# Weights of a small transformer tower stored in HBM in blocks of 512 columns

## What was changed

The host stores the weights as blocks of 512 columns: the HBM tensor goes from 128 x 44,544 to 87 x 128 x 512, so that a block is 256 KB in one stretch and a row of a block 2048 bytes. A load reads the blocks of its piece and writes the same places of `w` as before. The number of transfers, their order, their bytes and all else stay.

```diff
+COLS = 512
+
@@ block.sync
             def load(name):
-                sp.dma_start(w[:, place[name]], weights[:, source[name]]).then_inc(w_dma[name], 16)
+
+                blocks = slice(source[name].start // COLS, source[name].stop // COLS)
+                sp.dma_start(w[:, place[name]].rearrange("p (s f) -> p s f", f=COLS),
+                             weights[blocks].rearrange("s p f -> p s f")).then_inc(w_dma[name], 16)
@@ kernel
     shared = {
-        "weights": np.concatenate([chunks(w[n]) for n in source], axis=1),
+        "weights": np.concatenate([chunks(w[n]) for n in source], axis=1).reshape(P, -1, COLS).transpose(1, 0, 2),
```

## The computation

```python
h = silu(patches @ W1 + b1) @ W2 + b2                       # 16 x 36 tokens, 256 wide
h = h + linear_attention_block(ln(h))                       # own norms, qkv 256 x 768, out, FFN 256-1024-256 (gelu)
h = h + moe(ln(h))                                          # 2 shared + 16 routed experts 256-128-256, top 4
h = h + softmax_attention(ln(h))                            # for each token, its 16 heads attend to each other
h = h + gated_encoders(ln(h))                               # 4 encoder layers (attention, FFN 256-1024-256), top 2 by image

def gated_encoders(x):
    gate_logits = x.mean(axis=1) @ gate_w.T + gate_b
    _, top_idx = lax.top_k(gate_logits, 2)
    gate_weights = softmax(gate_logits, axis=-1)
    mask = zeros_like(gate_weights).at[arange(B)[:, None], top_idx].set(1.0)
    expert_outs = vmap(encoder_layer, in_axes=(None,) + (0,) * 12)(x, *layers)
    return einsum('be,ebsd->bsd', gate_weights * mask, expert_outs)
```

## Baseline

| | |
|---|---|
| time, median of 3 runs | 132.06 us (131.64 to 132.14) |
| profiled execution: time, span of the slowest core | 131.53 us, 128.9 us |
| spans of the eight cores | 127.4, 128.9, 126.9, 126.7, 126.5, 128.9, 126.0, 126.5 us |
| granted TensorE clock of the cores (mean) | 0.994, 0.983, 0.997, 0.995, 0.999, 0.981, 1.000, 0.998 |
| busy on the slowest core (core 5): TensorE, VectorE, ScalarE, GpSimd | 117.1, 69.4, 40.7, 30.3 us |
| chain that ended last | TensorE 73%, VectorE 14%, issue 7%, GpSimd 3% |
| moved | 25.79 MB in 7439 packets, mean 200 GB/s |
| queue of SyncE (q1), of ScalarE (q10) | 7136 packets, 25.33 MB; 290 packets, 0.28 MB |

### One profiled run, no edit

One profiled execution on the slowest core, in us unless ns is written; L12 is line 12 of the kernel. 1 busy time (PEld: TensorE's weight loads), 2 busy tenths in 40 slices (PEclk: granted clock), 3 DMA queues, 4 the chain that ended last, 5 costly groups with the idle time before them and its releaser, 6 DMA issues.

```text
span 128.9 us, 3188 instructions; the slowest of 8 cores (126.0 to 128.9 us)
## 1 busy us (share of the span) xinstructions
PE 117.1 (91%) x1245; PEld 102.1 (79%) x1245; DVE 69.4 (54%) x186; ACT 40.7 (32%) x116; POOL 30.3 (24%) x48
## 2 busy tenths in 40 slices
PE   6998888999999999798598999979999999999970
PEld 6995556899899997677567788758989899988960
DVE  0005463500656878389408578888757768551422
ACT  3015352243122060100101223654426446524310
POOL 8503100100171000107005500070180117225201
PEclk9999999999999999999869999999999999999998
DMA  3999999999999999999999751891001100000000
GB/s 81 255 279 312 319 335 344 325 342 354 327 352 348 322 253 217 229 325 419 310 306 295 290 191 38 295 370 50 10 5 34 37 5 0 0 0 5 0 0 23
DMA packets 7439, 25.79 MB, mean 200 GB/s; under 512 B 1349, under 2 KB 2457, under 8 KB 6145
## 3 DMA queue, kind: packets, MB, share of 16 engines
q1 hardware_dynamic: 7136, 25.33, 61.4%
q10 hardware_dynamic: 290, 0.28, 0.7%
HBM read 24.86 MB, written 0.07 MB: 193 GB/s over the span
## 4 chain that ended last, share of the span: by engine, by line
PE 73%; DVE 14%; issue 7%; POOL 3%; ACT 1%; POOLq 0%; DVEq 0%; ACTq 0%
PE f_bank L559 9%; PE f_bank L931 8%; PE f_bank L956 7%; PE f_bank L707 4%; PE a_bank L546 4%; POOL rstd L470 3%; PE a_bank L727 3%; PE a_bank L668 3%; PE a_bank L907 3%; DVE h L1339 2%; PE s_bank L727 2%; PE f_bank L546 2%; PE a_bank L790 2%; PE s_bank L859 2%; PE a_bank L587 2%
## 5 line engine op out<-in xcount | busy, mean ns | idle before, releaser
L470 POOL TENSOR_TENSOR rstd<-var_eps,minus_half 72x1 f32<-72x1 f32 x14 | 8.4, 604 | 80.4 <-DVE var_eps L1232 73.7
L931 PE MATMUL f_bank<-x,w 128*128 128x72 f32 x128 | 21.5, 260 | 0.2 <-ACT x L1163 0.2
L559 PE MATMUL f_bank<-zeros 128*128 128x128 f32 x132 | 19.4, 304 | 1.1 <-DVE zeros L1267 1.1
L559 PEld LDWEIGHTS f_bank<-zeros 128*128 128x128 f32 x132 | 18.4, 216 | 2.5 <-DVE zeros L1267 1.1
L931 PEld LDWEIGHTS f_bank<-x,w 128*128 128x128 f32 x128 | 19.0, 191 | 1.4 <-issue 0.8
L956 PE MATMUL f_bank<-w,hid 128*72 128x128 f32 x96 | 17.6, 274 | 0.0
L1175 ACT ACTIVATE hid<-f_bank,bias 128x72 f32<-128x72 f32 x32 | 10.2, 319 | 14.8 <-PE f_bank L931 14.5
L1230 DVE BATCH_NORM_STATS2 stats<-a_bank 72x6 f32<-72x256 f32 x4 | 1.7, 428 | 17.9 <-PE a_bank L668 7.3
L956 PEld LDWEIGHTS f_bank<-w,hid 128*72 128x72 f32 x96 | 10.1, 145 | 0.0
L1069 ACT ACTIVATE z<-centred,rstd 72x128 f32<-72x128 f32 x5 | 2.0, 401 | 15.7 <-POOL rstd L470 15.7
L1270 DVE BATCH_NORM_STATS2 stats<-a_bank 72x6 f32<-72x256 f32 x1 | 0.4, 428 | 9.8 <-PE a_bank L599 9.8
(11 more groups left out here) (215 smaller groups left out, 231.2 us busy)
## 6 DMA issues: line engine op xcount, KB each, us to landing
w<-in_weights SPq DMA_DIRECT2D x10, 1024.0 KB, 21.5
w<-in_weights SPq DMA_DIRECT2D x6, 768.0 KB, 21.8
w<-in_weights SPq DMA_DIRECT2D x9, 512.0 KB, 16.9
w<-in_weights SPq DMA_DIRECT2D x11, 256.0 KB, 16.1
w<-in_residuals SPq DMA_DIRECT2D x5, 288.0 KB
w<-w SPq DMA_DIRECT2D x18, 36.0 KB
scratch<-in_patches ACTq DMA_DIRECT2D x1, 216.0 KB, 4.0
kc<-in_constants SPq DMA_DIRECT2D x1, 208.0 KB, 8.8
```

The source lines that it names most:

```text
L470: nc.gpsimd.tensor_tensor(rstd[:, n:n + 1], var_eps[:, n:n + 1], minus_half[:], ALU.pow).then_inc(rstd_ready, 1)
L559: nc.tensor.matmul(o[:, 0:P], zeros[:], zeros[:], start=True, stop=True)
L931: product = nc.tensor.matmul(up_place(j), weight(f"e{e}_up", k, FF, slice(P * j, P * (j + 1))), x1[:, k], start=k == 0, stop=k == C - 1)
```

## On the chip

Run time went up by 3.7%.

| | before | after |
|---|---|---|
| time, median | 132.1 us (131.64 to 132.77, 4 runs) | 137.15 us (136.43 to 137.61, 4 runs) |
| ratio | | 1.037 (95% interval 1.031 to 1.044) |
| profiled execution: time, span of the slowest core | 131.53, 128.9 us (cores 1 and 5) | 136.43, 133.9 us (core 1) |
| packets, bytes | 7439, 25.79 MB | 13,967, 25.79 MB |

A forecast was written before the change was run, and what follows sets the result against it. TensorE, with its hand-overs to VectorE and GpSimd, was taken to bound the kernel. A start gain of 1 to 2.9 us on one core came to about minus 0.3 us overall, the lower rate costing nothing: 131.7 us, range 130.2 to 133.8.

The forecast's parts named there:

- which transfers end a wait: Whole kernel: weights load well ahead and hold the chain almost nowhere, so the change acts only where a transfer ends a wait.
- the bias rows at the start: Start, core 5: TensorE waits 1.8 us for 11 KB queued beside a weight piece; 2.9 us hang on it.
- the slack of the residual rows: Before the next root on GpSimd: rows land at 58.0 us, their sum takes 2.35 us, leaving 6.6 us to spare.
- a rate 10% lower: Weight flow ahead of the residual rows: uses 4 to 5 us of their slack and costs no time.
- its two bounds: Transfer rate of the weights with shorter packets: it could hold or fall by a third.
- The gain at the start: First norm on core 5: 1 to 2.9 us back there, likeliest sum about minus 0.3 us as another core sets the end.
- The strongest way to the other side: Flow ahead of the residual rows: 143 ns a packet adds about 18 us, 12 us past the slack; kernel about 143 us.

## Looking back

### Why the prediction was wrong

**The main cause.** The kernel became 3.7% slower (132.1 to 137.15 us) because packets of 2048 bytes lower the flow of weights from 335 to 306 GB/s and make their issue slower, so that SyncE and its queue are still busy with weights at 72 us, when six small SBUF copies of an encoder layer's values are to go out behind them. They landed by 85.2 us on the slowest core, VectorE waited 3.7 us for them, and TensorE, which had stood still, then ran at 1.2 GHz for some 8 us. On that core the wait cost 3.8 us and what followed, at the lower clock, 3.3 us; as it had come there 2.1 us earlier than before, its span grew by 5.0 us. With the copies alone moved to GpSimd's queue, and every weight still in packets of 2048 bytes, the kernel took 0.993 (0.984 to 1.001) of the time before.

**The step that failed: which transfers end a wait.** The prediction held that weights hold the chain almost nowhere, that the change could act only where a transfer ends a wait, and then looked at the waits that the profile before had: the bias rows at the start and the residual rows. The copies of the values showed no wait before, so they were not priced. They are issued behind the weights, on the weights' queue, and that made them the first to suffer from a slower flow. In the kernel before, their last packet ended only 2.3 to 4.3 us ahead of VectorE's product, by core. That is less than the slack of the residual rows, which was computed (6.6 us) and largely held: the residual rows landed 3.3 us later, at 61.3 us on core 0, and their sum was still ready 1.6 us before the next root could start. But landing within the slack was not without effect, as the prediction took it to be: GpSimd's sum of these rows can run at the same time as a product of VectorE, which then takes up to 2.4 us instead of 0.3, and a later landing moves the sum.

**The rate was judged rightly, its price was not.** The prediction said that a rate 10% lower costs no time. The rate fell by 8.7%, between its two bounds (unchanged, or lower by a third), and the kernel lost 5 us. That packet length lowers the rate, and the places in HBM hardly do, is shown by two kernels that have one without the other: long packets with every piece in one stretch flowed at 331 GB/s and took 1.000 (0.995 to 1.004) of the time before; packets of 2048 bytes in the old long rows (with 64 bytes between two blocks) flowed at 308 GB/s and took 1.056 (1.046 to 1.066). The Trainium skill, "Perfetto Trace Analysis", section "DMA Optimizations", advises batching small transfers, as from 2 KB to 4 or 8 KB, for throughput. The traces agree in direction, 306 against 335 GB/s, though here every transfer kept its size and only the packets that it is moved in became shorter.

**Behind the weights, at the issue and in the queue.** Copies of 36 KB that were issued from 71.9 us on were there only at 85.2 us, and the DMA engines were full until then (share 1.03 from 84 to 86 us). From the issue of the last of them to the end of their last packet it took 6.5 us, before 1.7 us (core 1). On another queue, beside the same stream of short packets, they landed 5.5 to 6.2 us after their issue. The Trainium skill, "DMA: Bandwidth & Descriptors", section "Queues, rings and completion order", says that each DMA engine takes the descriptors of a ring in order; both observations agree with it. SyncE itself was late too. Issuing the same 36 pieces in more packets took it so long that it came to the copies 1.9, 0.6 and 0.9 us after the values were written on the three cores that then waited for them (0, 1 and 5); before, it had stood waiting for the values on every core. The run with the copies on GpSimd's queue took them out of both, SyncE's issuing and its queue, so how the delay divides between the two is not shown.

**Which cores were hit.** Cores 0, 1 and 5 are those on which GpSimd's late sum of the residual rows ran beside no slowed VectorE instruction. Their values were written at 70.2 to 72.4 us, before SyncE had issued the weights ahead of the copies (71.9 to 73.3 us). On the other five cores the sum ran at the same time as a VectorE instruction, which took 1.2 to 2.4 us instead of 0.2 or 0.3; their values came later than SyncE's last weight issue ahead of the copies, and they waited 0.3 us for the copies at most. So the wait fell on the cores that came to it early. That the sum decided which these were is read from the traces; no run moved the sum alone.

**The clock made a step of it.** The prediction put nothing on the clock behind a new wait. In the changed kernel cores 0, 1 and 5 waited 4.0, 3.7 and 2.5 us for the copies and show a granted clock of 0.68, 0.68 and 0.79 from 82 to 98 us; cores 2 and 3 waited 0.2 and 0.3 us, kept 1.00, and core 3 ended at 127.4 us. In the profiled execution three of the eight cores were hit, and the metric takes the slowest. In the other three executions, which were not traced, six to eight cores show a mean granted clock of 0.947 to 0.969; in the profiled execution of the kernel before none is below 0.981.

**The gain at the start came on one core and was no gain of the kernel.** Shorter packets were to bring the bias rows sooner on the core that waited for them, worth 1 to 2.9 us there and little to the kernel, as another core would set the end. That core's wait went from 1.8 to 1.2 us and its first norm came 1.6 us earlier, but another core now waited 1.7 us for the patches, and the latest first norm began at 14.05 us instead of 14.22. That packet length has to do with either is not shown: the same core waited 0.5 and 0.7 us for the bias rows in two other kernels with long packets and showed no wait for them in two with short ones, and in these four the latest first norm began at 12.0 to 12.4 us.

**The strongest way to the other side** was named as a slower flow that makes something late, 143 us by way of the residual rows. That a slower flow makes something late was right; the consumer was another, and the rate of a third less that it supposed did not come. The residual rows themselves stayed within their slack.

### What to carry to other kernels

When a change slows a queue, list everything that travels on it, and above all the small late transfers that show no wait yet: their slack is the time between the queue running dry and their use, and they pay for what is issued ahead of them, in the queue and at the engine that issues. Here it was enough to put the six small copies on another engine's queue than the bulk stream. Price a new wait of TensorE together with the clock that it loses behind it; here the second was nearly as large as the first (3.3 and 3.8 us).

### What the runs showed of the hardware

- With 16 engines full, packets of 2048 bytes moved 306 GB/s, packets of 2 to 8 KB 335 GB/s (core 1, 13 to 46 us); places in HBM (long rows, or one stretch) made a difference of about 1% (335 and 331 GB/s with long packets, 308 and 306 with short ones).
- More packets also make issuing slow: a weight's issue on SyncE took 0.76 us in the median and 2.9 us at most on core 1 before, 1.35 and 8.9 us after. This was on the path: SyncE has 56% of the chain that ended last, where before it is not among the shares.
- A product of VectorE (128x144) took 0.31 us by itself, and up to 2.44 us when GpSimd's sum of 72x1024 (2.35 us) ran at the same time; it then ended within 0.2 us of the sum.

The lines for the issuing, of the kernel before and the kernel after (minimum, median and maximum in ns):

```profile
L422 SPq DMA_DIRECT2D w<-in_weights x36: 350/758/2914, 0.7 to 78.9; - x36
```
```profile
L426 SPq DMA_DIRECT2D w<-in_weights x36: 350/1352/8902, 0.7 to 79.2; - x36
```
